# Six input tiles loaded ahead of the tables, and the first batch's projections ahead of the update sums

## The chip, the cores and the metric

The kernel runs on one core of a Trainium2 chip. The core has a matrix engine (TensorE, PE in the profile; PEld is its weight load), a vector engine (VectorE, DVE), an activation engine (ScalarE, ACT), GpSimd (POOL) and SyncE (SP), which here only issues transfers. Each engine runs its own list of instructions in order, and engines wait for each other on semaphores. The metric is the device time of one execution in microseconds (us), the median of the runs.

## The reference

For an input `x` of 8 batches, 512 rows and 512 columns the kernel computes `x + s * g` with

```python
xn = layernorm(x)
q, k, v = xn @ Wq, xn @ Wk, xn @ Wv          # 8 query heads, 2 key/value heads of 64
q, k = rope(q), rope(k)
out = softmax(q k^T * scale, causal) @ v      # per head
geo = softmax(qp * kp, causal) @ v            # qp, kp: first 3 columns of q, k along fixed directions
s = (out + head_scales * (geo - out)) @ Wo
top_w, top_idx = top_k(xn @ gate_w.T, 2); rw = softmax(top_w)
weighted = (softmax(expert_atom_weights) @ atoms) * sigmoid(importance)     # 8 experts x 4096 values
g = silu(xn @ W.T + sum over the two experts of rw * (sparse 512 x 512 update of that expert) @ xn)
```

The 4096 values of each expert sit at positions `mask_idx` of a 512 x 512 matrix; positions can repeat, and the values of equal positions are then added.

## The kernel before

The 4096 rows of x are 32 tiles of 128 rows (tile t is part t % 4 of batch t // 4). Each tile is loaded to X, normalised to XN, stored to the DRAM tensor xn_d (the expert part gathers rows from it later), transposed on TensorE, and projected with Wq (`project_q`, 12 matmuls of 512 columns) and with Wk, Wv and the gate (`project_rest`, 12 of 264). Matrices are split in a leading and a rest part, so each product has three matmuls: `XTH`/`XTL` are the transposed tile's parts (`x_columns` on ScalarE, `low_x` on VectorE), `WXH`/`WXL` those of the weights. `rotate` applies rope on VectorE, `leading` (ScalarE) and `low` (GpSimd) split q and k again.

The order of each engine is the order in which the code is written; nothing reorders it. The program has four stages: a first stage up to about 110 us with the tables, the first batch's projections and the expert updates; then a loop of 64 head steps (8 batches x 8 heads) that also prepares the following batch; then the experts; then the output. The change is in the first stage alone.

In that stage there are three strands:

- Tiles 0 to 3 (the first batch): `stats(t)` waits for the tile, GpSimd makes `rstd`, `normalise(t)` writes XN and then calls `stats(t + 1)`. There are two buffers X and two XN. `normalise(t)` for t of 2 or more waits on `xn_out` until the store of XN of tile t - 2 has landed, since it overwrites that buffer.
- The update values: `EQ` marks equal positions (VectorE, L1600), 32 transposes of `importance` (L891) and 32 small products with `atoms` (L894; the trace has two passes of each) go to PSUM, VectorE makes UPD and UPR (L1608 to L1613), 32 matmuls add up equal positions (L904), VectorE takes the six sums, `EQB` keeps earlier positions only (L1626), and 32 more matmuls (L914) give the places DSTI.
- Zeros for upd_d (8 stores of 1 MB) and pair_d, issued by SP between the stores of XN.

After them come the transposes of ffn_W (to WT), the geometric columns, the rows of k and q, and the first scores. GpSimd closes the stage: `low` of the four tiles, `one_head_rows` (KG) of two heads, `rstd` of tile 4, four scatters to upd_d one after the other, and `rstd` of tile 5. Scatters and KG have fixed places in GpSimd's list, so `rstd` of tile 5 can't come before them.

All transfers of SP go through one queue. Before, its order is: identity, eaw, positions, x tiles 0 and 1, gate and projection weights, then 2 MB of positions for all partitions, importance, atoms (1 MB), rope and small tables, ffn_W (1 MB), and then `traffic(t)`: wait for XN of tile t, store it, load tile t + 2 into the X that is free now.

Of the kernel before, what the change touches and what calls it, by code (L numbers as in the profile page):

```python
# [10 lines left out]
ALU = mybir.AluOpType  # L11
# [3 lines left out]
P = 128  # L15
# [85 lines left out]
def build(nc, x, Wq, Wk, Wv, Wo, head_scales, gate_w, ffn_W, atoms, expert_atom_weights, importance,  # L101
# [10 lines left out]
    with ExitStack() as ctx:  # L112
# [173 lines left out]

        WF = GT[:].rearrange("p a n -> p (a n)")[:, 0:NC * C].rearrange("p (k c) -> p k c", k=NC)
# [32 lines left out]
        late_in = sem("late_in")  # L320
        passed = sem("passed")
# [5 lines left out]
        x_in = [sem(f"x_in{k}") for k in range(2)]  # L327
        xn_out = [sem(f"xn_out{k}") for k in range(2)]
# [106 lines left out]
        def _(sp):  # L435

            for dst, src in ((ident[:], c_ident), (eaw[:], expert_atom_weights),
                             (idx_t[:, 0, :], mask_idx.rearrange("(n p) -> n p", p=P))):
                sp.dma_start(dst, src).then_inc(early_in, 16)
            sp.dma_start(X[0][:], x_f[0:P, :]).then_inc(x_in[0], 16)  # L440
            sp.dma_start(X[1][:], x_f[P:2 * P, :]).then_inc(x_in[1], 16)
            sp.dma_start(gw[:], gate_w).then_inc(weights_in, 16)
            for dst, src in ((WQ, Wq), (WKV[:, :, 0:KC], Wk), (WKV[:, :, KC:2 * KC], Wv)):
                sp.dma_start(dst, src.rearrange("(k p) n -> p k n", p=P)).then_inc(weights_in, 16)
            for dst, src in ((idx_row, mask_idx.rearrange("(a s) -> a s", a=1).broadcast_to((P, NS))),
                             (imp_sb, importance), (at_sb, atoms), (rope[:], c_rope.rearrange("p (a i d) -> p a i d", a=2, i=NI)),
# [38 lines left out]
            for k in range(2):  # L485
                sp.wait_ge(xn_out[k], 16 * (NT // 2 + 1))
                sp.wait_ge(x_in[k], 16 * (NT // 2))
# [186 lines left out]
        def _(pe):  # L674
# [213 lines left out]
            pe.wait_ge(consts_in, 16 * 8)  # L888
# [8 lines left out]
            transpose_x(2)  # L897
            project_q(1)
            project_rest(1)
# [7 lines left out]
            transpose_x(3)  # L907
            project_q(2)
            project_rest(2)
# [6 lines left out]
            project_q(3)  # L916
            project_rest(3)
# [105 lines left out]
        def _(act):  # L1023
# [138 lines left out]
            act.wait_ge(pre["pe"], PE_IMP)  # L1162
            act.activation(SIG, SG[0][:, 0:NSC * E], ACT.Exp, scale=-1.0).then_inc(pre["act"], 1)
            x_columns(2)
            take_q(1)
            take_rest(1)
            x_columns(3)
# [3 lines left out]
            leading(0, 0)  # L1171
            take_q(3)
            take_rest(3)
            leading(0, 1)
# [48 lines left out]
        def _(dve):  # L1223
# [12 lines left out]
            def stats(t):  # L1236

                slot = t % 2
                dve.wait_ge(x_in[slot], 16 * (t // 2 + 1))
                dve.bn_stats(bst[:], X[slot][:]).then_inc(bst_made, 1)  # L1240
# [6 lines left out]
            def normalise(t):  # L1247
                dve.wait_ge(rstd_made, t + 1)
                dve.wait_ge(xn_out[t % 2], 16 * (t // 2 + 1))
                dve.tensor_scalar(XN[t % 2][:], X[t % 2][:], mv[t % 2][:, 0:1], rstd[t % 2][:, 0:1],  # L1250
# [187 lines left out]
            def expert_starts():  # L1438

                for k in range(2):  # L1440
                    dve.wait_ge(xn_out[k], 16 * (NT // 2 + 1))
                    dve.wait_ge(x_in[k], 16 * (NT // 2))
# [151 lines left out]
            dve.wait_ge(consts_in, 16 * 8)  # L1594
# [3 lines left out]
            step(dve.tensor_tensor(hs[:, 2, :], hs[:, 2, :], hs[:, 1, :], op=ALU.mult))  # L1598

# [19 lines left out]
            dve.wait_ge(fills, FILLS)  # L1619
# [169 lines left out]
```

## Time and profile before

| | |
|---|---|
| median of 3 runs | 1189.38 us (1187.5 to 1195.67) |
| the profiled execution | 1196.98 us, of which the span from first to last instruction is 1195.3 us |
| busy share of the span | PE 87%, PEld 74%, DVE 69%, ACT 49%, POOL 43% |
| chain that ended last | PE 57%, DVE 17%, ACT 11% |
| first 110 us | PE 69.9 us busy, DVE 58.0, ACT 28.3, POOL 30.6 |

The shares are means over four stages. The rows further down show the first stage by engine: each row of a timeline has the start in us, the duration, engine and line, what is written from what, and in brackets the idle time before it and what ended that.

### The profile page before, as it was taken

To read this page: it belongs to the slowest core of one execution; us is meant where nothing else is said; L and a number is where in the kernel's file an instruction comes from. 1 tells how busy PE (TensorE), PEld (TensorE's weight loads), DVE (VectorE), ACT (ScalarE), POOL (GpSimd) and SP (SyncE) were. 2 spreads that over 40 slices of the span, in tenths; PEclk is the share of its full clock that TensorE was granted. 3 is DMA by queue.
4 is the path that set the end of the run, shared out by engine and by line. 5 is a ranking of instruction groups with operands and counts; after the bars stand their busy time and mean duration, and the time that the engine had idled before them with its cause. 6 is when DMAs were issued, how large, how long until landed. Compare 5 with 4: busy or idle time off the path is not lost.

```text
span 1195.3 us, 21335 instructions
## 1 busy us (share of the span) xinstructions
PE 1045.6 (87%) x6536; PEld 880.4 (74%) x6537; DVE 821.9 (69%) x1811; ACT 587.7 (49%) x1691; POOL 514.0 (43%) x611
## 2 busy tenths in 40 slices
PE   2877989988988988988988999865899999988988
PEld 1855777877877877867877877764688888866866
DVE  3583876786776886776887787788544444457988
ACT  2033775676776775766775787545111111111322
POOL 2044373273273273373273373515433333316664
PEclk9577997998998998998998999665899999999999
DMA  9522131130141130130120114143454555449998
GB/s 258 245 88 55 36 27 28 45 44 21 48 30 32 52 39 19 54 37 19 54 38 10 28 19 141 37 143 97 150 164 161 165 160 167 160 155 300 387 360 297
DMA packets 66938, 130.55 MB, mean 109 GB/s; under 512 B 13992, under 2 KB 23368, under 8 KB 65640
## 3 DMA queue, kind: packets, MB, share of 16 engines
q1 hardware_dynamic: 49280, 93.66, 26.0%
q0 software_dynamic: 17584, 35.94, 10.9%
q8 instruction: 42, 0.69, 0.3%
q14 instruction: 32, 0.26, 0.1%
HBM read 76.67 MB, written 52.90 MB: 108 GB/s over the span
## 4 chain that ended last, share of the span: by engine, by line
PE 57%; DVE 17%; ACT 11%; issue 5%; POOL 4%; DMA 3%; SPq 2%; POOLq 0%; another core or an unknown queue 0%; DVEq 0%; ACTq 0%
PE O L801 7%; PE work L676 6%; PE sg L973 6%; PE sg L975 5%; PE sg L974 5%; PE work L693 4%; DVE PT L1356 4%; ACT PT L1082 4%; PE work L694 3%; PE work L695 3%; PE cb L676 3%; DVE NM L1337 3%; PE sg L762 3%; DVE DP L1501 2%; PE sg L763 2%
## 5 line engine op out<-in xcount | busy, mean ns | idle before, releaser
L1082 ACT ACTIVATE PT<-sg,NM 128x512 f32<-128x512 f32 (+3 forms) x256 | 135.0, 534 | 186.8 <-DVE NM L1337 186.8
L801 PE MATMUL O<-V,CTS 128*128 128x64 f32 x1280 | 180.2, 284 | 0.0
L577 POOL TENSOR_SCALAR KG<-KRX,onehot 24x512 fp32r<-24x512 f32 x64 | 127.5, 2003 | 120.3 <-PE sg L779 117.5
L801 PEld LDWEIGHTS O<-V,CTS 128*128 128x128 f32 x1280 | 173.5, 205 | 2.3
L1356 DVE SCALAR_TENSOR_TENSOR PT<-GT,RR,PT 128x512 f32<-128x512 f32 (+3 forms) x256 | 171.4, 690 | 2.3
L1337 DVE TENSOR_REDUCE NM<-sg 128x1 f32<-128x512 f32 (+3 forms) x256 | 115.8, 473 | 42.4 <-PE sg L764 38.6
L1093 ACT ACTIVATE GT<-sg,NMG 128x512 f32<-128x512 f32 (+3 forms) x256 | 135.7, 541 | 10.8 <-PE sg L779 10.1
L1207 ACT ACTIVATE XGTH<-work 128x512 fp32r<-128x512 f32 x72 | 43.1, 599 | 189.9 <-PE work L676 189.9
L762 PE MATMUL sg<-K,QT 128*128 128x512 f32 (+3 forms) x256 | 106.0, 414 | 26.6 <-ACT PT L1082 24.4
L1681 DVE TENSOR_SCALAR stage<-sg,GG 128x512 f32<-128x512 f32 x72 | 54.0, 751 | 108.7 <-PE sg L975 55.5
L973 PE MATMUL sg<-DPH,XGTH 128*128 x288 | 121.7, 423 | 5.6 <-DVE XGTL L1670 5.2
L693 PE MATMUL work<-WXH,XTH 128*128 128x512 f32 (+1 forms) x256 | 98.3, 384 | 23.0 <-DVE XTL L1261 23.0
L555 POOL TENSOR_TENSOR rstd<-veps,mhalf 128x1 f32<-128x1 f32 x32 | 24.4, 764 | 216.8 <-DVE veps L1245 215.0
L676 PE MATMUL cb<-ident,PT 128*128 128x128 f32 x640 | 114.0, 298 | 2.9 <-DVE PT L1356 2.9
L974 PE MATMUL sg<-DPL,XGTH 128*128 x288 | 114.5, 398 | 0.0
L975 PE MATMUL sg<-DPH,XGTL 128*128 x288 | 114.3, 397 | 0.0
L1101 ACT ACTIVATE CTS<-cb 128x384 f32<-128x384 f32 (+1 forms) x192 | 104.3, 543 | 19.2 <-PE cb L676 18.9
L777 PE MATMUL sg<-KG,QG 72*128 72x512 f32 (+3 forms) x256 | 98.8, 415 | 1.8 <-ACT PT L1082 1.0
L653 POOL DMA_INDIRECT stage<-xn_d,GI x72 | 74.1, 1030 | 57.7 <-POOL GI L650 55.9
L694 PE MATMUL work<-WXL,XTH 128*128 128x512 f32 (+1 forms) x256 | 90.9, 355 | 0.0
L695 PE MATMUL work<-WXH,XTL 128*128 128x512 f32 (+1 forms) x256 | 90.3, 353 | 0.0
L763 PE MATMUL sg<-K,QT 128*128 128x512 f32 (+3 forms) x256 | 86.4, 337 | 0.0
(230 smaller groups left out, 2531.6 us busy)
## 6 DMA issues: line engine op xcount, KB each, us to landing
y_d<-stage SPq DMA_DIRECT2D x72, 256.0 KB, 2.0
X<-in_L_attn_x SPq DMA_DIRECT2D x32, 256.0 KB
xn_d<-XN SPq DMA_DIRECT2D x32, 256.0 KB, 2.0
upd_d<-CTS SPq DMA_DIRECT2D x8, 1024.0 KB, 11.1
stage<-upd_d SPq DMA_DIRECT2D x16, 512.0 KB, 4.8
FA<-ao_d SPq DMA_DIRECT2D x32, 256.0 KB, 5.1
FX<-in_L_attn_x SPq DMA_DIRECT2D x32, 256.0 KB, 4.8
out<-FO SPq DMA_DIRECT2D x32, 256.0 KB, 4.5
```

The costliest lines, as they stand in the source:

```text
L577: pool.tensor_scalar(KG[g % 2][0:24, :], KRX[n % 2][0:24, :], onehot[0:24, h:h + 1], None, ALU.mult) \
L676: return pe.transpose(dst, src, ident[0:rows, 0:rows])
L693: pe.matmul(dst, XTH[i][:, c, :], WXH[:, c, cols], start=c == 0, stop=False)
L762: pe.matmul(bank[:, at_:end], q, K1[:, v, 0:end - at_], start=True, stop=False)
L801: last = pe.matmul(O[:, i, :], CTS[:, g % 2, o:o + P], V[:, n % 3, j, h // REP, :], start=j == 0, stop=j == i)
L973: pe.matmul(SG[k % 2][:], XGTH[k % 2][:, c, :], hi, start=c == 0, stop=False)
L974: pe.matmul(SG[k % 2][:], XGTH[k % 2][:, c, :], lo, start=False, stop=False)
L975: last = pe.matmul(SG[k % 2][:], XGTL[k % 2][:, c, :], hi, start=False, stop=c == NC - 1)
L1082: act.activation(PT[g % 2][:, OFF[i]:OFF[i] + w], SG[bank][:, at_:at_ + w], ACT.Exp, bias=NM[:, g % 2, i:i + 1], accum_out=LS[:, g % 2, 0, ...
L1093: act.activation(GT[:, g % 2, OFF[i]:OFF[i] + w], SG[bank][:, at_:at_ + w], ACT.Exp, bias=NMG[:, n % 2, i, h:h + 1], accum_out=LS[:, g % 2 ...
L1337: dve.tensor_reduce(NM[:, g % 2, i:i + 1], SG[bank][:, at_:at_ + P * (i + 1)], axis=AX, op=ALU.max, negate=True).then_inc(nm_made, 1)
L1356: dve.scalar_tensor_tensor(PT[g % 2][:, cols], GT[:, g % 2, cols], RR[:, g % 2, i:i + 1], PT[g % 2][:, cols], ALU.mult, ALU.add).then_inc( ...
```

## The change

SP's queue gets a new order: identity, tile 0, gate, Wq, tile 1, eaw and positions, Wk and Wv, tile 2, rope, tile 3, importance, atoms, the broadcast positions, the small tables, ffn_W, tiles 4 and 5. Tiles 2 to 5 go to the four halves of PT0 and PT1, which hold nothing before the first exponentials, with a semaphore `xs_in` each; `traffic(t)` loads into X from tile 6 on. Rope has a semaphore of its own, so `consts_in` counts seven transfers. The expert's positions and eaw no longer come first.

On TensorE tile 2's transposes and tile 1's projections move ahead of L891 and L894, and every later tile moves one place up against the sums; `project(3)` comes ahead of the counts (L914). On VectorE `normalise`, `low_x` and `rotate` move ahead in the same way, EQB moves ahead of the taking of the sums, and the geometric columns ahead of the places. On ScalarE tile 1's results are taken ahead of the exponential of importance, and `leading(0, 1)` comes ahead of tile 3's results. GpSimd's list is unchanged. Nothing is computed that was not computed before.

```diff
+        XS = [PT[k // 2][:, k % 2 * C:(k % 2 + 1) * C] for k in range(4)]
+        def x_tile(t):
+            return XS[t - 2] if 2 <= t < 6 else X[t % 2][:]
...
+            sp.dma_start(ident[:], c_ident).then_inc(early_in, 16)
+            load_x(0)
+            sp.dma_start(gw[:], gate_w).then_inc(weights_in, 16)
+            sp.dma_start(WQ, Wq.rearrange("(k p) n -> p k n", p=P)).then_inc(weights_in, 16)
+            load_x(1)
...
+            load_x(2)
+            sp.dma_start(rope[:], c_rope.rearrange("p (a i d) -> p a i d", a=2, i=NI)).then_inc(rope_in, 16)
+            load_x(3)
...
             sp.dma_start(WF[:], ffn_W.rearrange("(k p) c -> p k c", p=P)).then_inc(late_in, 16)
+            load_x(4)
+            load_x(5)
             def traffic(t):
                 row = t * P
                 sp.wait_ge(xn_made, t + 1)
                 sp.dma_start(xn_d[row:row + P, :], XN[t % 2][:]).then_inc(xn_out[t % 2], 16)
-                if t + 2 < NT:
-                    sp.dma_start(X[t % 2][:], x_f[row + 2 * P:row + 3 * P, :]).then_inc(x_in[t % 2], 16)
+                if 6 <= t + 2 < NT:
+                    load_x(t + 2)
...
             project_q(0)
             project_rest(0)
-            pe.wait_ge(consts_in, 16 * 8)
+            transpose_x(2)
+            project_q(1)
+            project_rest(1)
+            pe.wait_ge(consts_in, 16 * 7)
...
             last.then_inc(pre["pe"], 1)
-            transpose_x(2)
-            project_q(1)
-            project_rest(1)
+            transpose_x(3)
+            project_q(2)
+            project_rest(2)
...
             low_x(1)
-            dve.wait_ge(consts_in, 16 * 8)
+            normalise(2)
+            dve.wait_ge(consts_in, 16 * 7)
...
+            low_x(2)
+            normalise(3)
...
-            normalise(2)
+            dve.wait_ge(rope_in, 16)
+            rotate(0)
             dve.wait_ge(pre["act"], ACT_SIG)
             step(dve.tensor_scalar(SIG, SIG, 1.0, None, ALU.add))
             step(dve.reciprocal(SIG, SIG))
+            rotate(1)
+            low_x(3)
             dve.wait_ge(pre["pe"], PE_DELTA)
...
-            low_x(2)
-            rotate(0)
-            normalise(3)
+            dve.wait_ge(fills, FILLS)
+            step(dve.tensor_tensor(EQB.rearrange("p (n s) -> p n s", n=NSC), EQ.rearrange("p (n s) -> p n s", n=NSC),
+                                   before[:].unsqueeze(1).broadcast_to((P, NSC, P)), op=ALU.mult))
+            rotate(2)
             dve.wait_ge(pre["pe"], PE_SUM)
...
-            low_x(3)
-            rotate(1)
+            rotate(3)
+            geo_columns(0)
```

SP's queue before, from the broadcast positions (DP from mask_idx) to the second store of XN:

```order
L449 DMA DP<-in_L0_ffn_mask_idx 128x4096
...
L450 DMA GT<-in_L0_ffn_W 128x4x512
L454 DMA xn_d<-XN0 128x512 [waits xn_made]
L456 DMA X0<-in_L0_attn_x 128x512
L469 DMA pair_d<-CTS 128x528 [waits zero_made]
L472 DMA upd_d<-CTS 128x2048 x2
L454 DMA xn_d<-XN1 128x512 [waits xn_made]
```

and now:

```order
L452 DMA PT0<-in_L0_attn_x 128x512
L464 DMA rope<-in_c_rope 128x512
...
L470 DMA DP<-in_L0_ffn_mask_idx 128x4096
...
L471 DMA GT<-in_L0_ffn_W 128x4x512
L452 DMA PT1<-in_L0_attn_x 128x512 x2
L477 DMA xn_d<-XN0 128x512 [waits xn_made]
L492 DMA pair_d<-CTS 128x528 [waits zero_made]
L495 DMA upd_d<-CTS 128x2048 x2
L477 DMA xn_d<-XN1 128x512 [waits xn_made]
```

Tile 2's load stood behind the first store; now tiles 2 to 5 stand ahead of it.

VectorE before, from the statistics of tile 2 to the normalising of tile 2 (XN0):

```order
L1240 BN_STATS bst<-X0 128x6 [waits x_in0,stats_made,xn_made]
...
L1261 TENSOR_TENSOR XTL1<-work1,XTH1 128x512 [waits xh_made]
L1595 TENSOR_SCALAR hs<-hs 128x8 [waits consts_in]
...
L1600 TENSOR_TENSOR DP<-DP,idx_col 128x4096 [waits pre_dve]
L1250 TENSOR_SCALAR XN0<-X0,mv0,rstd0 128x512 [waits xn_out0,rstd_made,pre_dve]
```

and now, to the mark of equal positions:

```order
L1263 BN_STATS bst<-PT0 128x6 [waits xs_in0,stats_made,xn_made]
...
L1284 TENSOR_TENSOR XTL1<-work1,XTH1 128x512 [waits xh_made]
L1273 TENSOR_SCALAR XN0<-PT0,mv0,rstd0 128x512 [waits xn_out0,rstd_made]
...
L1284 TENSOR_TENSOR XTL0<-work0,XTH0 128x512 [waits xh_made,pre_dve]
L1273 TENSOR_SCALAR XN1<-PT0,mv1,rstd1 128x512 [waits xn_out1,rstd_made]
...
L1626 TENSOR_TENSOR DP<-DP,idx_col 128x4096
```

The normalising of tiles 2 and 3, each of which waits for a store (xn_out0, xn_out1), stands ahead of the mark.

TensorE before, from the end of tile 0's projections:

```order
L891 MATMUL sg0<-ident,DP 128x8 [waits consts_in]
L891 MATMUL sg0<-ident,DP 128x8 x31
L894 MATMUL sg1<-awT,DP 128x8 x32
L676 MATMUL work0<-ident,XN0 128x128 [waits work_free0,xn_made]
L676 MATMUL work0<-ident,XN0 128x128 x3
L693 MATMUL work1<-WXH,XTH1 128x512 [waits work_free1]
```

and now:

```order
L699 MATMUL work0<-ident,XN0 128x128 [waits work_free0,xn_made]
L699 MATMUL work0<-ident,XN0 128x128 x3
L716 MATMUL work1<-WXH,XTH1 128x512 [waits work_free1]
...
L917 MATMUL sg0<-ident,DP 128x8 [waits consts_in]
L917 MATMUL sg0<-ident,DP 128x8 x31
L920 MATMUL sg1<-awT,DP 128x8 x32
```

Tile 2's transposes and tile 1's projections changed places with the two blocks of small products.

## Rows read from the trace of the kernel before

**Rows 1.** The chain that ended last, in order of time: start, us, what

```profile
20.95 10.57 DMA X<-in_L_attn_x
...
36.52 3.51 PE sg L891 x32
40.02 13.75 PE sg L894 x64
...
86.37 4.08 POOL KG L577 x2
...
107.85 0.63 POOL rstd L555
```

**Rows 2.** Timeline of DVE in the first 126 us

```profile
7.35 0.69 DVE L1240 BATCH_NORM_STATS2 bst<-X 128x6 f32<-128x512 f32 x1
...
31.64 0.69 DVE L1240 BATCH_NORM_STATS2 bst<-X 128x6 f32<-128x512 f32 x1 [10.54 <-DMA X<-in_L_attn_x]
...
34.21 4.42 DVE L1600 TENSOR_TENSOR DP<-DP,idx_col 128x4096 bf16<-128x4096 int32 x1
...
53.88 0.42 DVE L1608 TENSOR_TENSOR UPD<-sg,DP 128x256 f32<-128x256 f32 x1 [11.22 <-PE sg L894]
...
55.91 0.69 DVE L1261 TENSOR_TENSOR XTL<-work,XTH 128x512 fp32r<-128x512 f32 x1
...
62.64 2.29 DVE L1626 TENSOR_TENSOR DP<-DP,before 128x4096 bf16<-128x4096 bf16 x1
```

**Rows 3.** Timeline of PE in the first 126 us

```profile
33.51 0.59 PE L693 MATMUL work<-WXH,XTH 128*128 128x264 f32 x1 [6.82 <-DVE XTL L1261]
...
53.70 1.11 PE L676 MATMUL work<-ident,XN 128*128 128x128 f32 x4
...
59.70 0.97 PE L904 MATMUL sg<-UPR,DP 128*128 128x24 bf16 x32
...
75.21 0.60 PE L676 MATMUL work<-ident,GT 128*128 128x128 f32 x4
...
84.51 1.07 PE L676 MATMUL work<-ident,TK 128*80 128x128 f32 x4 [6.08 <-DVE TK L1313]
...
100.84 0.80 PE L693 MATMUL work<-WXH,XTH 128*128 128x512 f32 x1 [1.95 <-DVE XTL L1261]
...
106.61 0.29 PE L695 MATMUL work<-WXH,XTL 128*128 128x264 f32 x1
```

**Rows 4.** Stretches: us, busy by engine, then granted clock, DMA share, GB/s

```profile
20.00:30.00 10.00, 5.52 (x16) 4.23 (x16) 1.11 (x2) 1.20 (x2) 0.00 (x0) 0.96 1.02 255
30.00:40.00 10.00, 6.49 (x45) 6.23 (x45) 7.91 (x11) 0.52 (x3) 0.55 (x1) 0.50 1.02 425
...
40.00:53.80 13.80, 13.80 (x66) 13.78 (x66) 2.38 (x4) 0.38 (x1) 0.55 (x1) 0.50 0.55 218
53.80:56.40 2.60, 2.60 (x9) 2.21 (x10) 2.35 (x6) 0.60 (x1) 0.00 (x0) 0.50 0.00 0
```

**Rows 5.** DMA issues from 10.2 to 11.2 us: KB each, us to landing

```profile
xn_d<-XN SPq DMA_DIRECT2D x1, 256.0 KB, 19.9
```

**Rows 6.** Timeline of SP's queue: start and duration of the issue

```profile
10.95 9.96 SPq L454 DMA_DIRECT2D xn_d<-XN  x1
```

**Rows 7.** Timeline of ACT in the first 126 us

```profile
12.78 1.91 ACT L1156 ACTIVATE WXH<-DP 128x2048 fp32r<-128x2048 f32 x1 [5.21 <-DMA DP<-in_L_attn_Wv]
...
77.97 1.09 ACT L1177 ACTIVATE WT<-work 128x512 f32<-128x512 f32 x2 [0.26 <-PE work L676]
```

**Rows 8.** Timeline of POOL, the last rest part of the first batch

```profile
82.57 1.26 POOL L549 TENSOR_TENSOR DP<-DP 128x512 f32<-128x512 f32 x1
```

**Rows 9.** Tile rt, the parts of a rotation: ns min/median/max, first and last start

```profile
L1279 DVE TENSOR_TENSOR rt<-QR,rope x32: 811/815/1201, 56.5 to 689.6; 128x640 f32<-128x640 f32 x32
L1280 DVE TENSOR_TENSOR rt<-QR,rope x32: 478/483/1014, 57.3 to 690.3; 128x320 f32<-128x320 f32 x32
L1282 DVE TENSOR_TENSOR rt<-QR,rope x32: 479/483/1555, 57.7 to 690.7; 128x320 f32<-128x320 f32 x32
```

More of the change, by code:

```diff
@@ L285, in build, with x_arrived @@
         attn.close()
+        XS = [PT[k // 2][:, k % 2 * C:(k % 2 + 1) * C] for k in range(4)]
+        def x_tile(t):
+            return XS[t - 2] if 2 <= t < 6 else X[t % 2][:]
+        def x_arrived(eng, t):
+            if 2 <= t < 6:
+                eng.wait_ge(xs_in[t - 2], 16)
+            else:
+                eng.wait_ge(x_in[t % 2], 16 if t < 2 else 16 * (t // 2 - 1))
         WF = GT[:].rearrange("p a n -> p (a n)")[:, 0:NC * C].rearrange("p (k c) -> p k c", k=NC)
@@ L327, in build @@
         x_in = [sem(f"x_in{k}") for k in range(2)]
+        xs_in = [sem(f"xs_in{k}") for k in range(4)]
         xn_out = [sem(f"xn_out{k}") for k in range(2)]
@@ L435, in _, with load_x @@
         def _(sp):
[L437 to L438 removed]
+            def load_x(t):
+                where = xs_in[t - 2] if 2 <= t < 6 else x_in[t % 2]
+                sp.dma_start(x_tile(t), x_f[t * P:(t + 1) * P, :]).then_inc(where, 16)
+            sp.dma_start(ident[:], c_ident).then_inc(early_in, 16)
[3 more added lines that the diff above has]
+            load_x(1)
+            for dst, src in ((eaw[:], expert_atom_weights), (idx_t[:, 0, :], mask_idx.rearrange("(n p) -> n p", p=P))):
                 sp.dma_start(dst, src).then_inc(early_in, 16)
[L440 to L443, printed above, removed]
+            for dst, src in ((WKV[:, :, 0:KC], Wk), (WKV[:, :, KC:2 * KC], Wv)):
                 sp.dma_start(dst, src.rearrange("(k p) n -> p k n", p=P)).then_inc(weights_in, 16)
[L445 to L446 removed]
+            load_x(2)
+            sp.dma_start(rope[:], c_rope.rearrange("p (a i d) -> p a i d", a=2, i=NI)).then_inc(rope_in, 16)
+            load_x(3)
+            for dst, src in ((imp_sb, importance), (at_sb, atoms),
+                             (idx_row, mask_idx.rearrange("(a s) -> a s", a=1).broadcast_to((P, NS))),
                              (rows_f[:], c_rows), (hs[:, 1, :], head_scales.rearrange("(a h) -> a h", a=1).broadcast_to((P, H))),
@@ L906, in _ @@
             last.then_inc(pre["pe"], 1)
-            transpose_x(3)
-            project_q(2)
-            project_rest(2)
+            project_q(3)
+            project_rest(3)
             pe.wait_ge(pre["dve"], DVE_EARLIER)
@@ L1171, in _ @@
             leading(0, 0)
+            leading(0, 1)
             take_q(3)
             take_rest(3)
-            leading(0, 1)
             for k in range(NC):
@@ L1249, in normalise @@
                 dve.wait_ge(xn_out[t % 2], 16 * (t // 2 + 1))
-                dve.tensor_scalar(XN[t % 2][:], X[t % 2][:], mv[t % 2][:, 0:1], rstd[t % 2][:, 0:1],
+                dve.tensor_scalar(XN[t % 2][:], x_tile(t), mv[t % 2][:, 0:1], rstd[t % 2][:, 0:1],
                                   ALU.subtract, ALU.mult).then_inc(xn_made, 1)
@@ L1625, in _ @@
                 step(dve.tensor_tensor(half, half, sums[:, :, 2, :], op=ALU.add))
-            step(dve.tensor_tensor(EQB.rearrange("p (n s) -> p n s", n=NSC), EQ.rearrange("p (n s) -> p n s", n=NSC),
-                                   before[:].unsqueeze(1).broadcast_to((P, NSC, P)), op=ALU.mult))
             assert count[0] == DVE_EARLIER
-            low_x(3)
-            rotate(1)
+            rotate(3)
+            geo_columns(0)
             step(dve.tensor_scalar(ibits[:, 0, :], idx_col[:], C - 1, C.bit_length() - 1,
@@ L1644, in _ @@
             step(dve.tensor_copy(RB[:], rows_f[:, NJ + E + 2:NJ + 2 * E + 2]))
-            rotate(2)
-            rotate(3)
-            geo_columns(0)
             choose(0)
```

16 lines of the change are left out of this document (7 added, 9 removed).

## Prediction

> **What bounds the kernel now.** I read the chain of waits first, then the timelines of the engines it names. The change touches the first 110 us, so the question is what sets the end of that stage; whatever the stage ends earlier, the head loop behind it starts earlier, with the same work.
>
> The chain runs through a load of x (20.95 to 31.52), then the two blocks of small products L891 and L894 (36.52 to 53.77), later GpSimd's KG at 86.37, and the rstd of tile 5 at 107.85 [rows 1]. The first of these is a real stall: VectorE stood 10.54 us before the statistics of tile 2, and behind them in its list was the rest part of tile 1, without which TensorE couldn't start `project_rest(0)`: it waited 6.82 us [rows 2, 3]. The load stood in SP's queue behind the 2 MB of positions, atoms and ffn_W, since it is issued only when the first XN exists. The second thing to see is the last one: from KG on, GpSimd does fixed work (two KG, rstd, four scatters, rstd) until 108.48, 22.1 us in all. So the gain of the change is the time by which KG starts earlier than 86.37.
>
> **The change part by part.** *The load that is no longer waited for.* Tiles 2 and 3 now land with the weights, and the 10.54 us in front of tile 2's statistics go. The next wait for the same tile is `normalise(2)`: XN0 must have been stored. That store landed at 10.95 + 19.9 = 30.85 us [rows 5, 6], hardly earlier than the load, as it too stands behind the tables. Now it stands behind four tiles more, 1.05 MB. At the 255 GB/s of 20 to 30 us these take 4.1 us, at the 425 GB/s of 30 to 40 us 2.5 us [rows 4]; that second rate belongs to a stretch that mostly stores zeros, so I take the first: the store lands at 34.95 (33.3 to 34.95). So a wait for a load becomes a wait for a store, 3.4 us later; but `low_x(1)` no longer stands behind it, and `project_rest(0)` is done before.
>
> The Trainium skill, "DMA: Bandwidth & Descriptors", section Specifications, gives 435 GB/s as the fabric's ceiling. By it the four tiles would cost 2.4 us and the sum below would end 1.7 us lower; the loads of 20 to 30 us don't come near it.
>
> *The start.* Eaw and the positions now come behind Wq, but ahead of Wk and Wv, which land by 12.78 in either order, being the same bytes [rows 7]. All that led to the first statistics took 7.35 us from the start [rows 2]; even if all of it came again after 12.78, the statistics would start by 20.1 and XN0 be there by some 22 us, far ahead of its store's turn in the queue. What follows of tiles 0 and 1 would be some 6 us late at worst, and TensorE has that time: its 6.82 us of waiting only move behind `project_rest(0)`. So I price it at nothing; without that cover it would cost up to 6 us.
>
> *TensorE to the end of the small products.* From 34.95: XN of tile 2, 0.6 (an estimate from the 0.69 of another pass over 128x512 [rows 2]); transposes 1.1; tile 1's two projections 6.05, by the pair that ran after a wait from 100.84 to 106.90 [rows 3]. L891 then starts at 42.7, against 36.52 before. The two blocks took 17.25 us [rows 1], at half the clock, 1.2 GHz, all the while (0.50 from 40 to 53.8 [rows 4]); at 2.4 GHz they would take no less than half, 8.6. I take 17.25, since TensorE was busy through that whole stretch and the clock did not rise, and rose only after the 128-row projections had started. The blocks end at 59.95, 6.2 us later than before. That is the price of putting projections ahead of them, and it comes back behind them.
>
> *From there to the sums.* Transposes of tile 3, `project(2)`: 53.70 to 59.70 was the same sequence, 6.0 us [rows 3], so 65.95. Beside it VectorE has the columns of tile 3 by 59.95 + 1.1 + 0.6 + 0.7 = 62.35 and makes UPD and UPR in 2.0 (53.88 to 55.91 [rows 2]), 64.4; so L904 waits for nothing and ends at 66.9 (0.97 [rows 3]). EQB, 2.3, is done by 66.7, and `rotate(2)` can start at 66.75, when ScalarE has taken tile 2 (0.8, an estimate from 0.55 for one copy of 128x512 [rows 7]). A rotation is 0.82 + 0.48 + 0.48 and a fourth instruction of the first one's shape, 2.4 with what overlaps; the longest second and third ones took 1.01 and 1.56 [rows 9], those beside GpSimd's rest parts, which in the new order start at the same time as this rotation. So 2.4 to 4.0; I take the middle, 3.2: 69.95. Taking the six sums lasts from the end of L904 to EQB, 60.67 to 62.64: 2.0, to 71.95. L914 takes as long as L904, 0.95: 72.9. Transposes and copies of ffn_W went from 75.21 to 79.06, 3.85 [rows 3, 7]: 76.75. ScalarE's leading parts and GpSimd's rest parts of tiles 2 and 3 then end 4.8 us later, as from 79.06 to 83.83 before [rows 7, 8]: **81.55**. KG also needs the geometric rows: `rotate(3)` and the columns from 71.95. Before, they ended by 84.51, 9.3 us after the last projection at 75.21 [rows 3], of which 0.8 is ScalarE's taking of tile 3: 8.5, nearly all of it beside GpSimd; without the 1.6 by which a rotation is stretched there, and as much for the columns (an estimate), 5.3. With 1.1 for transposes and 0.6 for the copy that is 79.0 to 82.1. So the two meet, and KG starts at about 81.6 instead of 86.37.
>
> What TensorE no longer does behind the small products is 6.0 us (one tile), and its wait for tile 3's columns and some half-clock time go; 6.2 us of later start are set against it. **Gain: 4.8 us.** What is late next is GpSimd's chain as before: KG, four scatters, rstd. The scores come from VectorE's places and choices, which now stand behind the geometric columns; by the same row durations they come about 4 us earlier, and TensorE would wait for rstd of tile 5 a little, as before. I see nothing that would give the gain back later: no instruction of the loop changed, and the loads from tile 6 on are issued at the same place.
>
> **The sum.** The profiled execution took 1196.98 us, 7.6 above the median; with 4.8 less it would be 1192.2. Set against the median, 1189.38 - 4.8 = 1184.6 us. One per cent is 11.9 us, about what a measurement of this kernel can tell from no change (the three runs shown span 8.2).
>
> **The rivals.** *The small products run at the full clock.* Now they follow 24 dense matmuls instead of following a wait. If the clock stays at 2.4 GHz through both blocks, they end 8.6 us sooner. VectorE then limits a little: from XN of tile 3 (its store behind 2.6 MB, at 425 GB/s 6.2 us after 34.95, 41.2) to `low_x(3)` it has 0.6 of its own, statistics of 1.2, the 4.42 us mark [rows 2], two rotations, 4.9, and the sigmoid, about 2.1 of the 2.38 us of VectorE from 40 to 53.8 [rows 4]: 13.2 us, 54.4 against 53.05, so 1.4 are lost: gain 12.0, 1177.4. For it: the clock had fallen before L891 started, in a wait. Against: 13.8 us of TensorE busy at 100% did not raise it [rows 4]. The Trainium skill, "TensorE: Matmul & The Clock Gate", Part 1, says that the default is throttled and that activity releases it; by that rule alone a busy TensorE keeps what the projections won, and 1177.4 would follow. The row at 40 to 53.8 disagrees in so far as this kind of activity released nothing. 13%.
>
> *A store takes the place of the loads for good.* If the second store lands late, `normalise(3)` holds the mark, the sigmoid and two rotations behind it on VectorE. It may start at 61.65 - 13.2 = 48.4 without harm, 7.2 us after my estimate; at 53.2 the gain is gone: 1189.4, and the change doesn't do what it says. For it: eight 1 MB stores of zeros share the queue. Against: from 30 to 40 us they moved at 425 GB/s. 7%.
>
> *Slower.* Each us by which the first store lands after 34.95 costs one, for in the new order L891 and L894, 17 us of work, stand behind it and not only tile 2. Break-even is a landing at 39.7. If the four tiles move at 100 GB/s, it lands at 41.35, and the time is 1191.0. For it: the issue of this store already stood 9.96 us in a full queue [rows 6]. Against: no stretch full of loads was that slow. 6%, a third of it beyond one per cent.
>
> **How the numbers follow.** The forecast, 1184.6, has 74%. Its own bounds: rotations without collision (0.8), the first store at 33.3 (1.7) and a few small products at the higher clock (2) give 1180; projections and rotations at their long ends give 1187.5; the spread of medians adds some 2 us. With the rivals on either side the range for 8 in 10 is 1175 to 1191. Faster by over 1% is half of the first rival and a little of the forecast's tail, 0.10; slower by over 1% 0.03; within 1% 0.87.
>
> **What would show it.** Right: VectorE's wait for tile 2's load is gone, and it waits some 10 us before XN of tile 2 until about 35; L891 starts near 42.7 and L894 runs at 0.50; the sums follow with no wait of TensorE for XTL; KG starts near 81.6 and rstd of tile 5 ends near 103.7. Wrong: L894 at 1.00, a wait of VectorE before XN of tile 3 beyond 48, TensorE idle before the transposes of tile 2 beyond 40, or a stage that ends earlier without the kernel ending earlier.

## The result and the profile after

The changed kernel took 1172.57 us (1169.63 to 1177.42, 8 runs) beside 1187.45 us (1182.1 to 1195.67, 8 runs) of the kernel before, timed beside it: a ratio of 0.988, 95% interval [0.984, 0.991]. Timed again on two chips (e9 and e12 below) it gave 0.990 [0.987, 0.994] and 0.986 [0.983, 0.990]. It is faster, by 1.0 to 1.4 per cent in the three, where 0.4 was forecast, and the time lies below the range. The sign and the mechanism at the front of the stage were as predicted; the size, and what ends the stage, were not.

The profiled execution took 1172.29 us, with a span of 1170.6 us. The chain that ended last, of the kernel after, in order of time (start, us, what):

```profile
24.65 7.29 DMA xn_d<-XN
...
39.11 2.07 PE sg L917 x32
41.18 11.41 PE sg L920 x64
```

Compare [rows 1]. The load of x is gone from the chain and a store of XN stands in its place. L917 and L920 are what L891 and L894 were. VectorE's timeline of the kernel after, where the load was waited for (start, us, ..., idle before and what ended it):

```profile
21.88 0.69 DVE L1263 BATCH_NORM_STATS2 bst<-PT 128x6 f32<-128x512 f32 x1
...
32.03 0.55 DVE L1273 TENSOR_SCALAR XN<-PT,mv,rstd 128x512 f32<-128x512 f32 x1 [7.66 <-DMA xn_d<-XN]
...
38.46 0.55 DVE L1273 TENSOR_SCALAR XN<-PT,mv,rstd 128x512 f32<-128x512 f32 x1 [2.89 <-DMA xn_d<-XN]
...
40.17 4.42 DVE L1626 TENSOR_TENSOR DP<-DP,idx_col 128x4096 bf16<-128x4096 int32 x1
...
54.91 0.41 DVE L1637 TENSOR_TENSOR UPD<-sg,DP 128x256 f32<-128x256 f32 x1
...
56.93 2.29 DVE L1645 TENSOR_TENSOR DP<-DP,before 128x4096 bf16<-128x4096 bf16 x1
```

The statistics of tile 2 start at 21.88 instead of 31.64 and wait for nothing [rows 2]. The wait is now that of `normalise(2)`, for a store, and VectorE has something to do while TensorE is in the small products: 40.17 to 51.6 without a gap, where it stood 11.22 us before UPD in the kernel before. TensorE's timeline in the same stretch:

```profile
32.63 0.66 PE L699 MATMUL work<-ident,XN 128*128 128x128 f32 x4 [3.66 <-DVE XN L1273]
...
39.04 2.14 PE L917 MATMUL sg<-ident,DP 8*128 8x8 f32 x32
41.11 11.48 PE L920 MATMUL sg<-awT,DP 64*128 64x8 f32 x64
52.52 1.11 PE L699 MATMUL work<-ident,XN 128*128 128x128 f32 x4
```

And stretches of it, with the granted clock, the DMA share and GB/s at the end of each line:

```profile
20.00:30.00 10.00, 7.08 (x28) 5.85 (x28) 3.46 (x9) 1.72 (x5) 0.55 (x1) 1.00 1.00 383
...
39.00:40.00 1.00, 1.00 (x17) 0.96 (x16) 0.82 (x3) 0.52 (x3) 0.00 (x0) 1.00 0.95 389
40.00:42.00 2.00, 2.00 (x28) 1.98 (x27) 1.97 (x3) 0.38 (x1) 0.00 (x0) 1.00 1.04 432
42.00:43.50 1.50, 1.50 (x16) 1.50 (x15) 1.50 (x1) 0.00 (x0) 0.00 (x0) 1.00 1.03 427
43.50:44.00 0.50, 0.50 (x6) 0.50 (x5) 0.50 (x1) 0.00 (x0) 0.00 (x0) 0.72 0.97 389
44.00:46.00 2.00, 2.00 (x11) 2.00 (x11) 1.97 (x4) 0.00 (x0) 0.00 (x0) 0.50 1.01 419
46.00:52.50 6.50, 6.50 (x31) 6.49 (x31) 5.48 (x8) 0.00 (x0) 0.00 (x0) 0.50 0.83 346
```

TensorE enters the small products at 2.4 GHz and falls to 1.2 GHz between 43.5 and 44, busy all the while. The two blocks take 13.55 us (39.04 to 52.59) instead of 17.25. In the last column, the queue moved 383 GB/s from 20 to 30 us, where the kernel before moved 255 [rows 4]. GpSimd's timeline at the end of the stage:

```profile
76.14 3.12 POOL L600 TENSOR_SCALAR KG<-KRX,onehot 24x512 fp32r<-24x512 f32 x2
...
95.02 1.17 POOL L578 TENSOR_TENSOR rstd<-veps,mhalf 128x1 f32<-128x1 f32 x1
```

KG starts 10.2 us earlier than before [rows 1]. The first exponential of head 1, which I use below as the end of the stage, starts at 109.61 instead of 122.52: 12.9 us, where the median moved by 14.9. So most of the gain is made in the stage, and none of it is seen to be given back. The rest of the span, from that mark to the end, was 1072.8 us before and 1061.0 after, but 1070.2 and 1072.5 in two more profiles of the changed kernel (e9, e12) and 1070.0 in the second of the kernel before: the 10 us by which this one profile's span is shorter still were not seen again.

KG's start does not set that mark, though. In the kernel before, the chain that ended last runs from KG through the scatters to `rstd` of tile 5 [rows 1]. In the kernel after it leaves GpSimd out and runs through `rotate(2)` (L1302 to L1305), the choice of experts (L1404), the geometric rows (L1342) and tile 4's projections (L1284, L716):

```profile
60.39 0.82 DVE rt L1302
62.16 1.51 DVE rt L1305
...
74.99 1.22 DVE LG L1404
77.78 1.69 DVE CMX L1342
...
90.93 0.70 DVE XTL L1284
91.68 0.80 PE work L716
```

In e9 it leaves GpSimd out as well; in e12, the same kernel again, it runs through KG and the scatters as before:

```profile
71.65 3.36 POOL KG L600 x2
...
92.97 0.63 POOL rstd L578
```

### The profile page after: what moved, and what is told of

Read it like the earlier page. It is cut to its first block, busy times and chain, and to the rows that moved or that the text cites. A ratio compares the mean times of both kernels' runs of the same rounds, so it can differ in the third digit from the quotient of the medians.

```text
span 1170.6 us, 21337 instructions
## 1 busy us (share of the span) xinstructions
PE 1032.2 (88%) x6536; PEld 868.7 (74%) x6537; DVE 821.9 (70%) x1811; ACT 587.9 (50%) x1691; POOL 516.5 (44%) x611
## 3 DMA queue, kind: packets, MB, share of 16 engines
q0 software_dynamic: 17584, 35.94, 11.2%
## 4 chain that ended last, share of the span: by engine, by line
PE 54%; DVE 19%; ACT 13%; issue 5%; DMA 4%; POOL 2%; SPq 2%; POOLq 0%; DVEq 0%; ACTq 0%
PE O L824 6%; PE work L699 6%; PE sg L996 6%; PE sg L998 5%; PE sg L997 5%; ACT PT L1105 4%; PE work L716 4%; DVE PT L1379 4%; PE work L717 3%; PE work L718 3%; DVE NM L1360 3%; PE sg L785 3%; PE cb L699 3%; DMA FY<-y_d,FI 3%; DVE DP L1524 2%
## 5 line engine op out<-in xcount | busy, mean ns | idle before, releaser
L1379 DVE SCALAR_TENSOR_TENSOR PT<-GT,RR,PT 128x512 f32<-128x512 f32 (+3 forms) x256 | 174.4, 702 | 2.3
L716 PE MATMUL work<-WXH,XTH 128*128 128x512 f32 (+1 forms) x256 | 96.2, 376 | 15.1 <-DVE XTL L1284 15.1
```

The lines of the kernel that those rows point to most:

```text
L716: pe.matmul(dst, XTH[i][:, c, :], WXH[:, c, cols], start=c == 0, stop=False)
L1379: dve.scalar_tensor_tensor(PT[g % 2][:, cols], GT[:, g % 2, cols], RR[:, g % 2, i:i + 1], PT[g % 2][:, cols], ALU.mult, ALU.add).then_inc( ...
```

## The experiments

There are sixteen further runs, each beside runs of the kernel before on its chip; e0, e9 and e12 are unedited kernels, and e13 is e6 once more. The marks of their profiles, in us: the start of XN of tile 2, start and end of the two blocks of small products, the start of KG, the first exponential of head 1 (the stage's end); then the ratio to the kernel before.

| kernel | XN 2 | blocks | KG | stage's end | ratio |
|---|---|---|---|---|---|
| before | 38.67 | 36.45–53.78 | 86.37 | 122.52 | 1 |
| e0, before again | 37.36 | 35.14–52.46 | 83.87 | 120.96 | one run |
| after | 32.03 | 39.04–52.59 | 76.14 | 109.61 | 0.988 [0.984, 0.991] |
| e9, after again | 31.18 | 36.62–51.01 | 72.59 | 108.43 | 0.990 [0.987, 0.994] |
| e12, after again | 28.88 | 34.31–48.65 | 71.63 | 107.64 | 0.986 [0.983, 0.990] |
| e1, loads alone | 32.97 | 28.57–41.92 | 73.72 | 109.84 | 0.992 [0.989, 0.995] |
| e2, order alone | 32.54 | 42.20–55.69 | 79.33 | 112.83 | 0.995 [0.993, 0.998] |
| e3, XN buffers | 22.25 | 31.52–47.33 | 70.46 | 106.44 | 0.986 [0.983, 0.988] |
| e4, tiles 4, 5 late | 31.79 | 38.80–52.06 | 78.86 | 113.28 | one run |
| e5, products first | 31.78 | 29.47–42.55 | 79.72 | 113.86 | 0.995 [0.993, 0.998] |
| e6, early loads first | 35.84 | 43.74–57.04 | 80.71 | 114.53 | one run |
| e7, mixed | 30.52 | 31.95–63.84 | 91.78 | 126.07 | 1.004 [1.002, 1.007] |
| e8, e3 and mixed | 22.03 | 27.72–58.16 | 86.09 | 120.97 | 1.000 [0.997, 1.003] |
| e10, products twice | 31.97 | 39.00–70.51 | 93.48 | 126.54 | one run |
| e11, early store | 27.61 | 33.13–48.76 | 71.66 | 105.00 | 0.988 [0.985, 0.992] |
| e13, e6 again | 32.10 | 38.83–53.42 | 77.20 | 111.33 | 0.991 [0.988, 0.994] |
| e14, positions first | 31.79 | 39.90–52.99 | 76.61 | 110.70 | one run |
| e15, atoms late | 24.50 | 32.95–48.26 | 71.67 | 105.06 | 0.988 [0.984, 0.992] |

In the kernel before, e0 and e1 XN of tile 2 stands behind the mark of equal positions, in e2 it waits for the load of tile 2, and in e3 and e8 for nothing; in the others it waits for the first store.

Where both are there, the stage's end and the ratio agree: with 121.7 as the mean of the two profiles before, e1's 11.9 us are 1.0 per cent, e2's 8.9 are 0.75, e7's -4.3 are -0.4, against measured 0.8, 0.5 and -0.4.

**The two halves of the change.** e0 is the kernel before, for the scatter of its marks; e9 the changed kernel. e1 has the loads and buffers of the change with the old order on the engines (the rope tables are counted with the others); e2 has the new order on all engines with the old transfers:

```
# e1: order as before; rope with the other tables
sp.dma_start(rope[:], c_rope.rearrange("p (a i d) -> p a i d", a=2, i=NI)).then_inc(consts_in, 16)
# e2: the tile's place and semaphore as before
return X[t % 2][:]
eng.wait_ge(x_in[t % 2], 16 * (t // 2 + 1))
```

> The kernel before, unchanged, profiled a second time, since the first profiled execution lay 9.5 us above the median of its runs. My theory: the whole gain arises in the first stage, so the time from the first exponential of head 1 to the end is that of the changed kernel within the scatter of executions; the first trace of before had 1072.8 us there and the changed one 1061.0. If the scatter is the reason, this trace has some 1063 us there and the first stage ends at 122.5 again. The rival (the changed order also speeds the head loop): it has 1070 or more again, at a total time near 1187.

> The changed kernel once more, beside the next three on the same chip. From the first exponential of head 1 to the end the traces so far have 1061 us (changed), 1067 (loads alone), 1070 to 1073 (before twice, order alone, own XN buffers). If that is scatter of executions, this trace ends its first stage at 109.6 again and has a rest between 1061 and 1073; the ratio to before is then about 1 - 12/1188 = 0.990, within the first interval. If the changed order itself makes the head loop faster, the rest is near 1061 again and the ratio near 0.986.

> The transfers and buffers of the changed kernel with the order of the engines before (rope counted with the small tables). Theory A, the stall: once the load of tile 2 is not waited for, project_rest(0) runs behind project_q(0), the small products start near 29 instead of 36.5, at the full clock for a while, and end near 42.5 instead of 53.8; all behind them moves by 11 us, KG starts near 75.3, and the time is some 11 us under before, the whole gain of the change. Theory B, the order: the gain comes from the projections standing ahead of the sums; then the loads alone give less than half, KG starts later than 81, under 6 us gained.

> The order of the engines of the changed kernel with the transfers before (tiles 2 and 3 loaded into X only when XN of tiles 0 and 1 exist). Theory A: VectorE waits for tile 2 until 31.6 again and tile 1's rest part behind it, the projections run from 33.5, the small products end near 56, 3.5 us after the changed kernel, KG starts near 79.6: 6 to 7 us under before. Theory B: nearly the whole gain, KG near 76.

From the stage's end to the last instruction e0 took 1070.0 us, which left open whether the changed order makes the head loop faster; e9, with 1070.2, doesn't bear that out.

The loads alone end the stage at 109.84, within the 107.64 to 109.61 of the whole change; the order alone at 112.83. Either half takes most of the stall away and the two don't add: the loads let tile 2 arrive, and the order takes what TensorE needs out from behind the wait. The whole timed a little better than e1 (0.988 and 0.992, not beside each other, intervals overlapping), so a worth of the order beyond the loads isn't shown.

**The store of XN.** e3 gives tiles 2 and 3 XN buffers of their own (in V, which is free then), so that they wait for no store. e11 issues the first two stores earlier in SP's list, with no more buffers:

```
# e3
return V[:, t - 1, :, :, :].rearrange("p i v d -> p (i v d)") if 2 <= t < 4 else XN[t % 2][:]
# e11: before the load of ffn_W
+ sp.wait_ge(xn_made, 1)
+ sp.dma_start(xn_d[0:P, :], XN[0][:]).then_inc(xn_out[0], 16)
```

> The changed kernel, with XN of tiles 2 and 3 in two parts of V that are free until batches 1 and 2, so that no store has to land before normalise(2) and normalise(3). If that store's wait bounds the first stage now, XN of tile 2 is made near 24.5 instead of 32.0, tile 1's projections follow those of tile 0 without a gap, the small products end near 47.6 instead of 52.6, KG starts near 71 and the time is some 5 us under the changed kernel. If the stage is bound elsewhere (VectorE's mark, GpSimd), under 1 us.

> The changed kernel, with the stores of XN0 and XN1 issued earlier in SP's list: XN0's ahead of ffn_W, XN1's behind tiles 4 and 5 and ahead of the next block of tables. If what is left of the stall is the place of the first store in the queue (theory A), XN of tile 2 starts near 27 us instead of 32.03, the small products near 33, KG near 71 instead of 76.14, the first exponential of head 1 near 106 instead of 109.61, and the time is about that of the version with XN buffers of its own (0.986 of the kernel before). If the store only waits in SP for the first XN and the queue runs dry meanwhile, or if the small products lose the clock that the projections leave them (they took 15.8 us in the version with own buffers, 13.6 in the changed kernel), the stage ends at 109 to 110 and the time is 0.988 to 0.991.

Both do what was expected of the store: XN of tile 2 starts at 22.25 and 27.61, and the stage ends at 106.44 and 105.00. But of the 9.8 us that e3 saves at XN of tile 2, 3.2 are left at the end of the stage (2.0 and 1.2 beside e9 and e12). TensorE is still in tile 0's projections, so the blocks start only 7.5 us earlier; they run 2.3 us longer; and from KG to the stage's end it takes 36.0 us, not 33.5. TensorE of e3:

```profile
31.52 2.14 PE L920 MATMUL sg<-ident,DP 8*128 8x8 f32 x32
33.59 13.74 PE L923 MATMUL sg<-awT,DP 64*128 64x8 f32 x64
```

and its stretches:

```profile
31.50:33.50 2.00, 2.00 (x33) 1.98 (x32) 2.00 (x1) 0.52 (x3) 0.00 (x0) 1.00 1.02 422
33.50:36.00 2.50, 2.50 (x15) 2.48 (x14) 2.43 (x5) 0.38 (x1) 0.00 (x0) 0.54 1.05 429
36.00:47.30 11.30, 11.30 (x55) 11.28 (x54) 5.24 (x7) 0.00 (x0) 0.00 (x0) 0.50 1.01 420
```

The blocks took 15.8 us here, with the clock down almost from L923's start, and 15.6 in e11. In ratio neither version can be told from the changed kernel (0.986, 0.988).

**The order on TensorE and VectorE.** e5 puts the small products back ahead of tile 1's projections and leaves all else as changed. e7 deals them out, up to three behind each of the 24 projection matmuls of tile 1, to hold the clock with dense work; e8 is e7 with e3's buffers:

```
# e5
- transpose_x(2); project_q(1); project_rest(1)   (ahead of the small products)
+ transpose_x(2); project_q(1); project_rest(1)   (behind them)
# e7
+ project_q(1, small[0:36])
+ project_rest(1, small[36:64])
```

> The changed kernel, with the two blocks of small products back ahead of tile 2's transposes on TensorE, so that they run while the store of tile 0 is awaited. Theory: that wait (28.8 to 32.6 on TensorE) is what the changed order leaves open; the blocks then run from 28.9 to some 42.3, the projections of tile 1 behind them to 48.8, the sums follow near 55, KG starts near 72 and the stage ends some 4 us earlier than in the changed kernel. Rival: VectorE's list (tile 3's XN, mark, two rotations, then UPD) is ordered for the other case and holds UPD back, with KG at 75 or later.

> The changed kernel, with the 96 small products of the two blocks put between the 24 matmuls of tile 1's projections (three to each), not behind them. Theory on the clock: the small products, which keep TensorE busy at 100%, don't hold the clock by themselves (it fell to 0.50 at 43.8 while they ran), dense matmuls among them do; then all runs at 1.00 and ends near 32.6 + 6.5 + 2.1 + 6.9 = 48 instead of 52.6, KG near 71.8. Rival: the clock follows the mean density, falls in the mixture as well, and projections and products both run at half: an end at 55 or later, slower than the changed kernel.

> Both: XN of tiles 2 and 3 in buffers of their own (no wait for stores) and the small products among tile 1's projections. If both theories hold, the products end near 26.2 + 6.5 + 2.1 + 6.9 = 41 (47.3 with own buffers alone), the count and the geometric rows follow 6 us earlier, KG starts near 65 and the first exponential of head 1 near 101; some 8 us under the changed kernel. If VectorE is next (its list up to tile 3's columns ends near 46), about half.

e5's products start at 29.47, earlier than anywhere but in e1 and e8, and the stage ends 4 to 6 us later than the changed kernel's. VectorE of e5 shows why:

```profile
44.74 0.69 DVE L1284 TENSOR_TENSOR XTL<-work,XTH 128x512 fp32r<-128x512 f32 x1 [10.45 <-ACT XTH L1053]
45.35 0.54 DVE L1273 TENSOR_SCALAR XN<-PT,mv,rstd 128x512 f32<-128x512 f32 x1
...
47.05 4.42 DVE L1626 TENSOR_TENSOR DP<-DP,idx_col 128x4096 bf16<-128x4096 int32 x1
...
59.03 0.41 DVE L1637 TENSOR_TENSOR UPD<-sg,DP 128x256 f32<-128x256 f32 x1
```

VectorE's new list has `low_x(2)` ahead of EQ, and that now waits for the transposes behind the small products. So VectorE's new order without TensorE's is worse than neither (e1, 109.84); TensorE's new order alone was not run.

e7 fell to the other side: the blocks with tile 1's projections took 31.9 us instead of some 20, at 0.50 from 33 on, and those of e8 30.4. In the changed kernel the clock was at 0.50 from 34 to 36 too, behind the wait for the store, but back at 1.00 by 37, within the projections. Among the small products of e7 it didn't come back while they lasted; in e8, with no such wait ahead, it fell at 31, some 3 us after the first of them. Dealing the small instructions among dense ones held no clock and lost what the projections had. Stretches of e7:

```profile
33.00:40.00 7.00, 7.00 (x26) 4.23 (x25) 3.76 (x7) 0.00 (x0) 0.00 (x0) 0.50 1.01 421
40.00:50.00 10.00, 10.00 (x36) 7.39 (x36) 5.34 (x5) 0.60 (x1) 0.00 (x0) 0.50 1.02 422
```

**Does a TensorE that is busy keep its clock?** e10 does both blocks twice over, with the same results; the second copy is

```
+ for n in range(NSC):
+     last = pe.transpose(SG[0][:, n * E:(n + 1) * E], imp_sb[:, n * P:(n + 1) * P], ident[A:A + E, A:A + E])
+ for n in range(NSC):
+     last = pe.matmul(SG[1][:, n * E:(n + 1) * E], at_sb[:, n * P:(n + 1) * P], awT[:], start=True, stop=True)
```

> The changed kernel with the two blocks of small products done a second time right behind the first: the same values are written again. If a TensorE that is busy with these small instructions doesn't hold its clock (theory A), the first copy takes 13.5 to 14.5 us with the clock falling in it, the second 17.2 us at 0.50 throughout, and the stage ends some 17 us later. If the clock of the blocks depends on when they run and not on what stands ahead of them, the second copy runs partly or wholly at 1.00 and takes 8.6 to 13 us.

TensorE of e10, and its stretches:

```profile
39.00 2.14 PE L917 MATMUL sg<-ident,DP 8*128 8x8 f32 x32
41.06 12.19 PE L919 MATMUL sg<-awT,DP 64*128 64x8 f32 x64
53.18 3.58 PE L922 MATMUL sg<-ident,DP 8*128 8x8 f32 x32
56.69 13.82 PE L925 MATMUL sg<-awT,DP 64*128 64x8 f32 x64
```

```profile
43.50:46.00 2.50, 2.50 (x13) 2.50 (x14) 2.47 (x4) 0.00 (x0) 0.00 (x0) 0.50 1.00 419
46.00:53.00 7.00, 7.00 (x34) 7.00 (x34) 0.96 (x2) 0.00 (x0) 0.00 (x0) 0.50 0.93 390
53.00:57.00 4.00, 4.00 (x36) 3.95 (x35) 0.00 (x0) 0.20 (x1) 0.00 (x0) 0.50 0.04 18
57.00:70.50 13.50, 13.50 (x65) 13.48 (x64) 4.50 (x6) 0.18 (x1) 0.00 (x0) 0.50 0.01 1
```

It doesn't. The first copy took 14.2 us, with the clock falling inside it, the second 17.3 us, all of it at 1.2 GHz, the same as the two blocks of the kernel before. What the blocks gain is the clock that the projections leave, and no more.

**What sets the landing of the first store.** e4 takes tiles 4 and 5 out of the queue ahead of the store. e6 and e13 put eaw and the positions back at its front, e14 the positions alone; e12 is the changed kernel on the chip of e13 to e15; e15 puts the atoms' 1 MB behind the store.

```
# e4
- load_x(4); load_x(5)
- if 6 <= t + 2 < NT:
+ if 4 <= t + 2 < NT:
# e15, in traffic(0), behind the store (and out of the list of tables)
+ sp.dma_start(at_sb, atoms).then_inc(consts_in, 16)
```

> The changed kernel, with tiles 4 and 5 loaded behind their XN stores and not ahead of the first one: 0.52 MB less ahead of the store of XN0. At the 255 GB/s that the prediction took the store lands 2.1 us earlier than 32.03 us, at 29.9; at the 383 GB/s of the changed kernel 1.4 us earlier, at 30.7; if the tables and not the bytes set the store, it does not move by more than 0.5 us. The stage's end moves with the store or by less.

> The changed kernel, with eaw and the positions back at the front of the queue, as in the kernel before. The prediction priced this at nothing: the first statistics and XN of tile 0 move, XN of tile 2 stays within 1 us of 32.03 and KG within 1.5 us of 76.14. The rival: the late start is passed on to project_rest(0), and all later marks move with XN of tile 0.

> The changed kernel once more, unedited, beside the three others on one chip: the scatter of the store's landing (XN of tile 2 started at 32.03, 31.18 by this kernel's two profiles, 31.97 with the small products twice) and of the stage's end (109.61, 108.43). Both theories expect XN of tile 2 within 1 us of these and 0.988 to 0.990 of the kernel before.

> The version with eaw and the positions at the front of the queue a second time; the first look had XN of tile 2 at 35.84 and the first exponential of head 1 at 114.53. If their place in the queue is worth 3.8 us, XN of tile 2 starts at 35 to 36 again and the time is about 0.992 of the kernel before. If the first look was scatter of the queue's rate, it starts at 31 to 33 and the time is that of the changed kernel within 0.2 per cent.

> Only the positions (16 KB, of the two small loads) at the front of the queue, eaw where the changed kernel has it. If an early place of the positions holds up the queue, XN of tile 2 starts near 35.8; if eaw does, or if it was scatter, near 32.

> The changed kernel with the load of the atoms (1 MB to 64 partitions) behind the store of XN0. In the changed kernel the queue moved 159 to 236 GB/s from 12.5 to 20 us, between 383 and 347 on either side. If that slow stretch is the load of the atoms, it moves behind the store: the store lands 5 to 6 us earlier (XN of tile 2 near 26.5), the small products start near 34 and the stage ends 4 to 5 us earlier, near 105. If the rate belongs to the time and not to this load, the store lands 1 MB at 390 GB/s = 2.7 us earlier, near 29.3. If the small products then wait for the atoms, they start later than XN of tile 2 plus 7 us.

e4: XN of tile 2 at 31.79, beside 31.97 in e10 on the same chip. No price of the two tiles shows. Their early load is what the end of the stage needs, though: VectorE of e4 waits for tile 4 ahead of EQ, and the stage ends at 113.28:

```profile
44.55 0.69 DVE L1261 BATCH_NORM_STATS2 bst<-PT 128x6 f32<-128x512 f32 x1 [5.99 <-DMA PT<-in_L_attn_x]
```

e6, e13 and e14: XN of tile 2 started at 35.84, 32.10 and 31.79. The prediction had priced this place in the queue at nothing. e6 is 3.9 us later than e10 on its chip, but e13, the same edit, came out at 31 to 33, where its expectation put scatter, and e14 near 32, where its expectation put eaw or scatter. They are 3.2 and 2.9 us later than e12 on their chip, but e12 itself missed its expectation (within 1 us of the earlier ones): without any edit of the queue XN of tile 2 started at 32.03, 31.78 (e5), 30.52 (e7), 31.18 (e9), 31.97 (e10) and 28.88 (e12). SP issued that store between 21.2 and 24.7 us in the nine profiles with this queue, at 23.6 in e13 and e14, and at 28.4 in e6. So one of three lies outside the scatter. e13's time, 0.991 beside 0.986 of e12, is later, with intervals that overlap. A price of this place isn't shown.

e15: XN of tile 2 at 24.50, 4.4 us earlier than in e12 and earlier than in any profile of the changed kernel. Stretches of e12, then of e15:

```profile
12.50:15.00 2.50, 1.12 (x4) 0.72 (x4) 2.04 (x5) 1.81 (x3) 0.59 (x2) 1.00 0.69 138
15.00:17.50 2.50, 0.00 (x0) 0.00 (x0) 2.46 (x2) 0.09 (x1) 2.15 (x1) 1.00 1.01 210
...
25.00:27.50 2.50, 1.90 (x14) 1.59 (x13) 0.00 (x0) 1.11 (x4) 0.00 (x0) 1.00 1.05 407
```

```profile
12.50:15.00 2.50, 1.11 (x4) 0.71 (x4) 2.15 (x5) 1.79 (x3) 0.59 (x2) 1.00 0.71 170
15.00:17.50 2.50, 0.00 (x0) 0.00 (x0) 2.47 (x2) 0.00 (x0) 2.03 (x1) 1.00 1.00 426
...
25.00:27.50 2.50, 2.50 (x19) 2.35 (x17) 1.08 (x4) 0.76 (x2) 0.55 (x1) 1.00 0.97 198
```

With the atoms moved, 15 to 17.5 us goes from 210 to 426 GB/s, and a stretch of 198 appears at 25 to 27.5, behind the store. So a slow rate goes with the load of the atoms; the one at 12.5 to 15 us stays and belongs to something else that wasn't tried. The store landed 4.4 us earlier, between the 2.7 of the bytes alone and the 5 to 6 of the whole slow stretch. TensorE was still in tile 0's projections until 27.1, though, and KG started at 71.67, as in e12 (71.63); the stage ended at 105.06, 2.6 us earlier, all of it behind KG. The ratio (0.988) is again that of the changed kernel.

## Why the prediction was right and wrong

*Right.* The stall before tile 2's statistics went, a wait for a store took its place, TensorE does tile 0's projections meanwhile, GpSimd's KG moved with it and nothing was seen to be given back in the head loop. The loads alone (e1) confirm that the load of tile 2 was the stall. None of the three rivals as such came about: the clock neither stayed through both blocks nor was it down throughout; the second store was there at 38.46, long before 48.4; and the first store landed before, not after, the estimate.

*Wrong is the size, 4.8 us for 12.9.* The rate that the first term below went by is split by these two stretches of the kernel before (GB/s at the end of each line):

```profile
20.00:25.00 5.00, 3.83 (x11) 3.23 (x12) 1.11 (x2) 0.60 (x1) 0.00 (x0) 1.00 1.00 157
25.00:30.00 5.00, 1.69 (x6) 1.00 (x4) 0.00 (x0) 0.60 (x1) 0.00 (x0) 0.91 1.05 353
```

From the two profiles, the 8.1 us between 4.8 and 12.9:

- **The landing of the first store** was priced at 30.85 plus 1.05 MB at 255 GB/s, 34.95; measured 32.03: 2.9 us. The 255 GB/s of 20 to 30 us was taken for the rate of any load. It is the mean of 157 up to 25 us and 353 after, and e15 shows that such a slow stretch goes with one table, the atoms, which stood ahead of this store in the old queue as well. At 353 GB/s the four tiles cost 3.0 us (an estimate from that rate) and not 4.1. The base was high too: with the old queue the same store landed at 29.65 in e0 and 29.89 in e2. And with one and the same queue XN of tile 2 starts anywhere from 28.88 to 32.03. "So I price it at nothing", of eaw and the positions, is neither borne out nor refuted: with them back in front it starts at 32.10 and 35.84.
- **The small products**: 17.25 us at half the clock were taken because TensorE had been busy through the whole stretch without its clock rising. That reads one thing rightly, that this work doesn't raise the clock (e10's second copy: 17.3), and misses another, that it begins with the clock it finds. It found 1.00, and took 13.55: 3.7 us. The rival had the start right and the end wrong: it let the full clock last. The Trainium skill, "TensorE: Matmul & The Clock Gate", Part 1, says that activity releases the throttle; the rows of e10 show a TensorE at 100% busy with these instructions that falls to 0.50 and stays there.
- **From XN of tile 2 to L917**: 7.0 for 7.75: tile 2's transposes ran at 1.00 and took 0.4 us up to the first projection, where 1.1 was taken: 0.7 us.
- **From L920's end to KG**: 23.6 for 21.6, the other way, 2.0 us. Tile 3's transposes and `project(2)` took 7.0 us for 6.0, at 0.50 up to 57.3, and `rotate(2)`, beside GpSimd's rest parts, took 4.5, where 2.4 to 4.0 were allowed and 3.2 taken.
- **The tail**: "from KG on, GpSimd does fixed work", and with it "What is late next is GpSimd's chain as before". This step failed as well. From KG to the end of `rstd` of tile 5 GpSimd took 22.1 us before, but 20.1 after, 20.3 in e9 and 22.0 in e12; and in the profile after and in e9 that chain isn't the one that ended last, so the time by which KG starts earlier is not the gain. From KG to the first exponential of head 1 it took 36.15 us before and 33.47 after: 2.7 us. It took 37.1 in e0, 35.8 in e9 and 36.0 in e12.

2.9 + 3.7 + 0.7 - 2.0 + 2.7 = 8.0, and 4.8 + 8.0 = 12.8 of the 12.9. The first two are the steps that carry the error, and they repeat: in e9 and e12 the blocks took 14.4 and 14.3 us and XN of tile 2 started at 31.18 and 28.88. The 2.7 of the tail are the first profile's alone; in e9 and e12 KG started 3.6 and 4.5 us earlier than there, and the stage ended 1.2 and 2.0 us earlier.

*The range* was too narrow for the same reason: the clock was either half or full in it, with most of the chance on half, and the landing's bounds (33.3 to 34.95) were the bounds of one term, on a base read from a single trace. How far below the range the time fell is partly chance: the kernel before took 1187.45 us beside it, 1.9 less than the 1189.38 of the sum, and at e9's ratio of 0.990 the time would lie inside, at 1177.6.

## What to carry to other kernels

When a load leaves the critical path, look for what stands next on the same queue, and price its landing from the transfers ahead of it one by one: their rates differed by a factor of two here. Take the same landing from several profiles before you explain a difference of 3 us by an edit. The small matmuls here began at the clock that the work ahead left them and were faster behind dense work than among it. Two halves of a change that remove the same stall don't add up; time each alone before you give credit to either. And read the chain that ended last again after the change: the engine that closed the stage before need not close it now.

## What the runs showed of the hardware

- The landing of one store behind some 8 MB scattered by 3 us with one and the same queue: XN of tile 2, which waits for it, started at 28.88 to 32.03 in six profiles.
- A 1 MB load to 64 partitions went with a queue at about 200 GB/s, while the broadcast positions and plain tiles moved at 350 to 430. The Trainium skill, "DMA: Bandwidth & Descriptors", section Specifications, has 435 GB/s as the ceiling; the stretches that don't hold such a load come near it (426, 407), those that do lie at half.
- Eight-column fp32 matmuls, busy at 100%, lost a granted clock of 1.00 within their block and didn't get it back in the 26 us that followed (e10, 44 to 70.5). Mixed among the matmuls of tile 1's projections, all of it ran at 0.50 from 33 us on (e7) and from 31 on (e8).
- How soon it fell differed: some 2 us after the blocks began in e3, 4.5 us in the changed kernel. The blocks took 15.3 to 15.8 us in e3, e11 and e15, and 13.1 to 14.6 in the other versions with undivided blocks that began at 1.00. No run shows what makes the difference.
